# Softmax denominators of four attentions: from 32 products to ScalarE's accumulator, one reciprocal, one widening and one product

**Profiler page.** How to read it: one execution, slowest core, us unless ns; L and a number is a source line. 1 busy time by engine, 2 the same in 40 slices (tenths; PEclk the granted TensorE clock), 3 DMA queues, 4 the chain that set the end, 5 groups by cost and what they waited for, 6 DMA issues and landing times. The chain is left out here.

```text
span 3032.3 us, 67869 instructions
## 1 busy us (share of the span) xinstructions
PE 2532.5 (84%) x22988; PEld 1946.9 (64%) x22988; DVE 2112.1 (70%) x3999; ACT 1605.4 (53%) x4063; POOL 351.5 (12%) x812
## 2 busy tenths in 40 slices
PE   2788878787878748997999997999857777799998
PEld 1555656565556545665999995666425556699997
DVE  4999999999999867887111115888778887533333
ACT  2566666666666416775344433777117775344443
POOL 0000000000000001112000000111015554000000
PEclk9898989898888869997999998999779998899999
DMA  2000000000000000000000000000000000000001
GB/s 86 2 3 2 3 2 3 2 3 2 3 2 2 1 0 9 9 9 17 8 14 7 14 0 5 9 8 8 0 6 14 16 14 14 4 10 10 10 10 31
DMA packets 41609, 28.04 MB, mean 9 GB/s; under 512 B 8528, under 2 KB 37712, under 8 KB 41424
## 3 DMA queue, kind: packets, MB, share of 16 engines
q1 hardware_dynamic: 41552, 27.29, 3.1%
HBM read 25.18 MB, written 2.10 MB: 9 GB/s over the span
## 5 line engine op out<-in xcount | busy, mean ns | idle before, releaser
L1074 ACT ACTIVATE attention_space<-pb,nmax 128x128 f32<-128x128 f32 x2048 | 570.7, 413 | 187.5 <-DVE nmax L1408 127.0
L1742 DVE SCALAR_TENSOR_TENSOR X<-pb,expert_space,X 128x128 f32<-128x128 f32 x768 | 216.2, 344 | 586.3 <-PE pb L940 585.7
L1249 ACT ACTIVATE expert_space<-pb,expert_space 128x512 f32<-128x512 f32 x512 | 323.8, 687 | 469.9 <-PE pb L929 443.1
L634 PE MATMUL pb<-cst,attention_space 128*128 128x128 f32 x2048 | 372.6, 312 | 170.8 <-ACT attention_space L1074 166.6
L940 PEld LDWEIGHTS pb<-expert_space 128*128 128x128 f32 x4096 | 484.6, 192 | 32.9 <-DVE X L1742 18.6
L940 PE MATMUL pb<-expert_space 128*128 128x128 f32 x4096 | 486.2, 276 | 18.9 <-ACT expert_space L1249 18.9
L1353 DVE COPY_PREDICATED attention_space<-attention_space 128x1552 f32<-128x1552 uint8 (+2 forms) x192 | 447.8, 2332 | 7.5 <-DVE attention_space L1344 1.7
L634 PEld LDWEIGHTS pb<-cst,attention_space 128*128 128x128 f32 x2048 | 251.1, 156 | 258.9 <-ACT attention_space L1074 234.3
L929 PE MATMUL pb<-XTs,w1s 128*128 128x512 f32 x1536 | 396.7, 403 | 1.0 <-POOL w1s L488 1.0
L929 PEld LDWEIGHTS pb<-XTs,w1s 128*128 128x128 f32 x1536 | 278.4, 190 | 52.8 <-issue 1.9
L1408 DVE TENSOR_REDUCE nmax<-pb 128x4 f32<-128x512 f32 x384 | 238.5, 684 | 73.1 <-PE pb L675 68.1
(11 more groups left out here) (223 smaller groups left out, 3764.9 us busy)
## 6 DMA issues: line engine op xcount, KB each, us to landing
ctxb<-ctx_t SPq DMA_DIRECT2D x128, 64.0 KB, 1.7
expert_space<-f_w SPq DMA_DIRECT2D x16, 256.0 KB, 2.8
expert_space<-f_w SPq DMA_DIRECT2D x32, 128.0 KB, 2.1
ctxv<-ctx_t SPq DMA_DIRECT2D x32, 64.0 KB, 1.7
out<-X SPq DMA_DIRECT2D x1, 2048.0 KB, 8.7
wat<-attn_w SPq DMA_DIRECT2D x1, 1024.0 KB
attention_space<-iota_in SPq DMA_DIRECT2D x1, 516.0 KB
wf<-f_w SPq DMA_DIRECT2D x1, 512.0 KB
```

The source lines that it names most:

```text
L634: t = nc.tensor.transpose(pbank[4 + r % 2][:, j * S:(j + 1) * S], prob[:, QH * r + j, :], ident)
L1074: e = nc.scalar.activation(prob[:, h, :], src, ACT.Exp, bias=nmax[:, h:h + 1])
L1249: nc.scalar.activation(hT[g % 2][:, c, :], pbank[(g * nch + c) % H_BANKS][:, :], ACT.Gelu, bias=b1b[p][:, c:c + 1]).then_inc(e_gelu, 1)
L1742: a = V.scalar_tensor_tensor(X[:, b, :], pbank[4 + g % Y_BANKS][:, t * D:(t + 1) * D], WGT[:, bass.ds(2 * pair + (b * n + p), 1)], X[:, b, ...
```

**Timings so far.**

| what | number |
|---|---|
| median of 3 runs | 3032.38 us (3031.14 to 3034.41) |
| profiled execution | 3034.4 us, span 3032.3 us |
| busy: TensorE, VectorE, ScalarE, GpSimd | 2532.5, 2112.1, 1605.4, 351.5 us |
| one tile of the first attention (maxima at 502.86 and 533.63) | 30.77 us |
| one tile of the masked attention (scores at 1261.47 and 1269.21) | 7.74 us |
| one tile of the last attention (maxima at 2400.11 and 2409.16) | 9.05 us |
| exponentials, line 1074 | x2048, 413 ns each, 570.7 us busy |
| denominators, line 656 | x4096 matrix passes, 137.0 us busy |
| reciprocal of 128x128, line 1465 | x128, 955 ns each, 122.2 us busy |

**Task.**

```python
scores = jnp.einsum('bhqd,bhkd->bhqk', q, k) / jnp.sqrt(jnp.float32(dk))
scores = jnp.where(m, scores, jnp.float32(-1000000000.0))
att = jax.nn.softmax(scores, axis=-1)        # exp(s - max) / sum over the keys
out = jnp.einsum('bhqk,bhkd->bhqd', att, v)
out = out.transpose(0, 2, 1, 3).reshape(B, S, D)
return out @ Wo + bo
```

**Patch.** ScalarE's exponentials also give each head's sum (`accum_out`). VectorE inverts the 128x16 sums, GpSimd repeats each inverse over the 8 columns of its head, and TensorE turns the resulting 128x128 once, in place of the 32 products with ones. VectorE copies the turned inverses from PSUM to SBUF where it inverted before. Two counters, `rsum_ready` and `rwide_ready`, order this.

```diff
 # GpSimd
+                def widen_sums(k):
+                    pool.wait_ge(rsum_ready, n0 + k + 1)
+                    if follows(l, k):
+                        pool.wait_ge(pv_mm, n0 + k)
+                    pool.tensor_tensor(rwide[:].rearrange("p (h d) -> p h d", d=HD),
+                                       rsum[:].unsqueeze(2).broadcast_to([128, H, HD]),
+                                       ones[:].rearrange("p (h d) -> p h d", d=HD), ALU.mult).then_inc(rwide_ready, 1)
...
 # first attention
                         bias_x(k)
                         spread_v(k + 1, 1 - p)
+                        widen_sums(k)
...
 # masked attentions
                     with pool.Fori(0, B - 2) as k:
+                        widen_sums(k)
                         spread_v(k + 1)
                         hide_row(k + 2)
                         bias_x(k + 1)
...
 # last attention
                     with pool.Fori(0, B - 2) as k:
+                        widen_sums(k)
                         roots(k + 2)
                         spread_v(k + 1)
                         expand_keys(k + 2)
                         bias_x(k + 1)
...
 # TensorE
                 def denominators(k):
-                    for j in range(QH):
-                        for r in range(QUADS):
-                            q = slice(32 * r, 32 * r + 32)
-                            m = nc.tensor.matmul(p_den[q, :], ones4[:, 32 * j:32 * j + 32], probT[:, r, j * S:(j + 1) * S],
-                                                 start=(j == 0), stop=(j == QH - 1))
-                    m.then_inc(pv_mm, 1)
+                    pe.wait_ge(rwide_ready, n0 + k + 1)
+                    nc.tensor.matmul(p_den, rwide[:], ident,
+                                     start=True, stop=True).then_inc(pv_mm, 1)
...
 # ScalarE, exponentiate(k, r)
                     if follows(l, k):
                         act.wait_ge(pt_mm[r], n0 + k)
+                        act.wait_ge(rsum_ready, n0 + k)
...
-                        e = nc.scalar.activation(prob[:, h, :], src, ACT.Exp, bias=nmax[:, h:h + 1])
+                        e = nc.scalar.activation(prob[:, h, :], src, ACT.Exp, bias=nmax[:, h:h + 1],
+                                                 accum_out=esum[:, h:h + 1])
...
 # VectorE
+                def invert_sums(k):
+                    for r in range(QUADS):
+                        dve.wait_ge(exp_done[r], n0 + k + 1)
+                    if follows(l, k):
+                        dve.wait_ge(rwide_ready, n0 + k)
+                    V.reciprocal(rsum[:], esum[:]).then_inc(rsum_ready, 1)
...
 # divide(k)
-                    V.reciprocal(rden[:], p_den).then_inc(rden_ready, 1)
+                    V.tensor_copy(rden[:], p_den).then_inc(rden_ready, 1)
...
 # first attention: route_slopes(k, p, between, late), after the fifth of its six shifts
                         if i == 0:
                             between()
+                        elif i == 4:
+                            late()               # invert_sums(k - 1)
...
 # masked attentions
                         if left > 2:
                             leave_keys(k + 2)
+                        if left > 1:
+                            invert_sums(k + 1)
                         if not first:
                             residual(k)
...
 # last attention
                         if not first:
                             residual(k)
+                        if left > 1:
+                            invert_sums(k + 1)
                         if left > 3:
                             head_norms(k + 3)
```

More of the change, by code:

```diff
@@ L119, in bass_decoder_stack @@
         nmax = sb("nmax", [S, H])
-        mx = sb("mx", [S, H])
+        esum = sb("esum", [S, H])
+        rsum = sb("rsum", [S, H])
+        rwide = sb("rwide", [S, D])
         rden = sb("rden", [D, S])
@@ L227, in bass_decoder_stack @@
         o_mm = sem("o_mm")
+        rsum_ready = sem("rsum_ready")
+        rwide_ready = sem("rwide_ready")
         pv_mm = sem("pv_mm")
@@ L459, in attention @@
                     bias_x(B - 1)
+                    widen_sums(B - 1)
                 elif l in MASKED:
@@ L468, in attention @@
                         bias_x(k + 1)
+                    widen_sums(B - 2)
                     spread_v(B - 1)
+                    widen_sums(B - 1)
                     bias_x(B - 1)
@@ L1365, in floors, with route_slopes @@
                     mask(1)
-                def route_slopes(k, p, between):
+                def route_slopes(k, p, between, late):
                     for i in range(BITS):
@@ L1491, in between, with late @@
                                 tokens(k + 2)
+                        def late():
+                            if not first:
+                                invert_sums(k - 1)
                         if not last:
                             floors(k, p)
-                            route_slopes(k, p, between)
+                            route_slopes(k, p, between, late)
                         else:
                             between()
+                            late()
                         if not first:
```

**Forecast.** The first attention was taken as bound by VectorE and an equally long TensorE loop, the masked ones by ScalarE. Adding +150, +140 and +78 us gave about +370, rounded down to +350: 3380 us, 8 times in 10 between 3200 and 3560.

**Outcome.** Slower: a run takes 9.1% more time than it did.

The kernel took 3308.82 us (3304.51 to 3310.31) against 3032.9 us before: ratio 1.0908, 95% interval 1.0889 to 1.0927, slower by 9%. The profiled execution has a span of 3307.0 us, 274.7 us more than before. Four stages hold nearly all of it. In TensorE's rows the count after the x is of matrix passes, two to a product of 4-byte numbers: the 32 products with ones spoken of above are 16 products in 32 passes (four quarters of four heads, in `denominators`), and the same holds for those with v and those for the positions.

The account below looks back on a forecast made before the run.

Parts of the forecast that it names:

- 0.15 us more for each exponential: All attentions, ScalarE: delivering a sum lengthens each exponential by 0.15 us, between 0.05 and 0.25, so 2.4 us a tile.
- forecast of +150 us for the masked attentions: Masked layers, bound by ScalarE: 62 steady tiles times 2.4 us for slower exponentials, about +150 us.
- forecast of +140 us: First attention: outputs delayed by slower exponentials and tables by GpSimd's passes, 31 tiles times 4.5 us, about +140 us.
- 2.4 us a tile for slower exponentials: First attention: the slower exponentials delay TensorE's outputs by 2.4 us in each tile.
- 2.1 for GpSimd's two passes in a row: First attention: GpSimd spreads v, then widens the sums; the product waits, so tables start some 2.1 us later.
- 2.5 us a tile that were forecast: Last layer: 0.7 us for the inversion's wait ahead of the head norms, 1.8 for slower exponentials; 31 tiles, +78 us.
- What was saved didn't matter: Masked loop: removing 32 products (about 1 us of TensorE) and the 955 ns reciprocal matters little, lying beside ScalarE's exponentials.

**Why the prediction was right, and where it was not.**

The prediction said slower, 3380 us with a range of 3200 to 3560; 3308.82 us were measured. Two causes carry the outcome, both shown by runs.

**ScalarE's sums cost an instruction each, on the path.** The prediction named the exponentials as what bounds the masked attentions and a slower exponential as the main loss there. That holds: with the accumulator reads alone added to the old kernel the two masked attentions lost 46.9 and 47.5 us; with everything of the change but the reads they lost 1.7 and 0.9; with the whole change 53.8 and 49.5. What was mis-sized is the read: the prediction estimated 0.15 us more for each exponential, from a ScalarE copy of 0.20 us, between 0.05 and 0.25. The trace shows a read of 0.25 us on average that overlaps its neighbours, so that sixteen exponentials became 1.45 us longer, 0.09 each. The forecast of +150 us for the masked attentions became +103.

**In the first attention TensorE waits for the widened sums, and VectorE's shift decides when they come.** The forecast of +140 us came out at +138.3, but the agreement is luck: its parts were not as put. It added 2.4 us a tile for slower exponentials to 2.1 for GpSimd's two passes in a row. The runs showed otherwise. VectorE moves position terms there with six predicated copies a tile, called shifts. A GpSimd pass that starts beside one of them ended only with it: the widening took 0.40 us by itself and 2.50 us beside a shift. Putting the widening first in GpSimd's order gained only 9.4 us over the whole attention, and inverting the sums a whole shift later lost nothing there (1091.5 us against 1091.4). Inverting a shift earlier, with the widening first, removed the wait and brought the attention from 1091.4 to 992.6 us. So 98.8 us are that wait (69.8 us) and the slower products behind it. The 39.5 us that remain over the kernel before are 1.27 us a tile. That this is what the reads add to the stretch of exponentials and turns was not tested by itself; added alone to the old kernel the reads cost 60.4 us in this attention. The two terms don't add up as the prediction had them: without any reads the attention took 1115.4 us, more than with them, as the outputs then ended earlier, TensorE only waited longer for the same shift (107.1 us over the stage instead of 69.8), and the products for the tables behind that wait took 108.5 us instead of 82.1.

The Trainium skill, "SBUF — State Buffer", section "SBUF: two separate sides", says that VectorE and GpSimd share one pair of SBUF interfaces under an exclusive lock, held for a whole instruction when VectorE's has two SBUF inputs and GpSimd's reads SBUF. The trace agrees, with 2.50 us beside the predicated copy, whose data and mask both lie in SBUF, and 0.40 us without.

**The clock was left out.** The prediction had no term for TensorE's clock. Behind the wait, 2.25 us on average (69.8 over 31 tiles), the 16 products for the positions took up to 4.79 us instead of 3.73 (122.2 us instead of 112.0 over the stage), those for the tables 82.1 us instead of 64.4, and the first attention's mean granted clock fell from 0.88 to 0.82. With the old 16 products with ones put back ahead of the wait, as mere filling, tables and positions took 61.4 and 112.0 us, and the first attention fell from 1091.4 to 1060.8 us: added work made it faster by 1 us a tile. The single passes of the positions took between 272 and 275 ns at one level and up to 423 ns at the other of the clock's two levels, 2.4 and 1.2 GHz. The Trainium skill, "TensorE: Matmul & The Clock Gate", section "Part 1: The HAM clock gate (the "warmup" mystery)", calls the lower level the default, which activity lifts; the kernel with the filling bears that out with a granted clock of 0.85.

**The last attention.** The prediction saw that the inversion, put ahead of the head norms, would wait for the last exponentials. It does: the inversion waits 1.10 us in one tile and 33.5 us over the stage, which lost 30.9, and the norms start 4.11 us after the scaling of the heads instead of 2.96. But of the 2.5 us a tile that were forecast (0.7 for that wait, 1.8 for the exponentials) only 1.00 came. The reads alone, added to the old kernel, cost 0.27 us a tile (8.4 us in all); everything of the change but the reads cost 0.53 (16.5 us), with 18.4 us of waiting before the inversion. The traces suggest why the 1.8 was too large: after the first twelve exponentials ScalarE waits for the heads' projections, and before the change it stood idle there for 0.92 us, room that the reads could use.

**What was saved didn't matter** in the masked attentions, as forecast. The 16 products with ones and the 955 ns reciprocal were gone there in the kernel with everything of the change but the reads, and these attentions took 241.4 and 240.7 us, not less than the 239.7 and 239.8 before. In the first attention the saving may be worth something: with the reads and without the wait it lost 39.5 us, less than the 60.4 of the reads added to the old kernel. No run separates that.

**What to carry to other kernels.**

Price a sum from ScalarE's accumulator as an instruction of its own, and look first whether ScalarE's stretch is what bounds the stage. A GpSimd pass that an in-order TensorE waits for ended here with the long VectorE copy that it began beside, so it must begin beside one that ends before TensorE needs the result: one shift earlier, and first in GpSimd's order, was worth 98.8 of the first attention's 1091.4 us, while the order alone was worth 9.4. When a new wait stands in TensorE's stream, count the wait and then the slower products behind it.

**What was not expected of the hardware.**

- The accumulator is read by an instruction recorded by itself, 0.19 to 0.32 us long, that adds only 0.09 us to each exponential of a tile (1.45 us for sixteen), as it overlaps its neighbours.
- A small GpSimd pass ran to the end of VectorE's predicated copy in every order tried: 2.50 us for a widening that takes 0.40, and up to 2.26 us in the kernel after (1.47 at the median) for a spreading of v that takes 0.45 behind the copy.
- Useless products ahead of a wait gained 28 us over the kernel after, as the first attention's granted clock rose (0.85 for 0.82).
